# Attended values take their bank before the scores, one more step before the last weights, and a limit of two banks a step

**Profile.** How to read it: one execution, slowest core, us unless ns; L and a number is a source line. 1 busy time by engine, 2 the same in 40 slices (tenths; PEclk the granted TensorE clock), 3 DMA queues, 4 the chain that set the end, 5 groups by cost and what they waited for, 6 DMA issues and landing times.

```text
span 1865.8 us, 27544 instructions
## 1 busy us (share of the span) xinstructions
PE 1753.6 (94%) x9204; PEld 853.6 (46%) x9204; DVE 1156.6 (62%) x2783; ACT 1151.5 (62%) x1554; POOL 891.5 (48%) x811
## 2 busy tenths in 40 slices
PE   5899999999999999999999999999999999999994
PEld 3444454454544445454543445445454444544453
DVE  5465647566475774746657575665656767375757
ACT  3566756666566765666656765666657676566653
POOL 2445445545544544556545454545545465544620
PEclk9899999999999999999999999999999999999997
DMA  5200000100200000010110000001020000000000
GB/s 166 46 13 1 1 12 1 24 12 13 57 1 12 1 18 7 1 35 1 46 24 1 12 1 24 1 1 35 1 57 1 2 1 24 12 1 1 1 12 12
DMA packets 96606, 32.32 MB, mean 17 GB/s; under 512 B 76304, under 2 KB 90704, under 8 KB 96464
## 3 DMA queue, kind: packets, MB, share of 16 engines
q1 hardware_dynamic: 96464, 30.56, 7.8%
HBM read 13.48 MB, written 4.19 MB: 9 GB/s over the span
## 4 chain that ended last, share of the span: by engine, by line
PE 75%; DVE 10%; ACT 7%; issue 5%; POOL 2%; DMA 0%; ACTq 0%; DVEq 0%; POOLq 0%; SPq 0%
PE attended L1290 21%; PE key_scores L1271 19%; PE misc L1200 7%; PE misc L1330 5%; PE max_scores L1249 5%; PE misc L1300 3%; PE misc L1370 2%; DVE relu L1934 2%; ACT relu L1648 2%; PE misc L1361 1%; PE misc L1434 1%; ACT probs L1657 1%; PE misc L1423 1%; PE misc L1205 1%; DVE row_stat L2225 1%
## 5 line engine op out<-in xcount | busy, mean ns | idle before, releaser
L1657 ACT ACTIVATE probs<-key_scores 128x1024 f32<-128x1024 f32 x512 | 524.2, 1024 | 481.0 <-PE key_scores L1271 401.8
L2429 POOL TENSOR_TENSOR prob_sum<-prob_sum,probs 128x512 f32<-128x512 f32 x383 | 491.7, 1284 | 151.3 <-ACT probs L1657 128.7
L1290 PE MATMUL attended<-probs,values 128*64 128x512 f32 x2048 | 557.7, 617 | 0.1
L1934 DVE CUSTOM_DVE_ANT_0 relu<-max_scores,relu 128x512 f32<-128x512 f32 x508 | 330.2, 687 | 330.3 <-PE max_scores L1249 329.2
L1271 PE MATMUL key_scores<-q_high,k_chain 64*128 64x512 f32 x2048 | 460.4, 446 | 13.0 <-ACT probs L1657 12.0
L1271 PEld LDWEIGHTS key_scores<-q_high,k_chain 64*128 64x128 f32 x2048 | 192.8, 185 | 453.2 <-issue 240.2
L1954 DVE TENSOR_TENSOR running_sum<-running_sum,probs 128x512 f32<-128x512 f32 x384 | 266.3, 693 | 11.1 <-ACT probs L1657 3.1
L1648 ACT ACTIVATE relu<-max_scores 128x1024 f32<-128x1024 f32 x254 | 259.0, 1020 | 21.5 <-PE max_scores L1249 15.8
L2425 POOL TENSOR_TENSOR prob_sum<-probs 128x512 f32<-128x512 f32 x64 | 82.1, 1283 | 359.0 <-PE misc L1300 352.3
L1249 PE MATMUL max_scores<-k_max,q_high 64*128 64x512 f32 x1016 | 210.2, 409 | 27.2 <-DVE row_max L1934 19.2
L1271 PE MATMUL key_scores<-q_low,k_chain 64*128 64x512 f32 x1024 | 204.3, 395 | 0.0
(11 more groups left out here) (435 smaller groups left out, 1929.0 us busy)
## 6 DMA issues: line engine op xcount, KB each, us to landing
k_chain<-k_chain SPq DMA_DIRECT2D x32, 256.0 KB, 3.7
shift_row<-row_max SPq DMA_DIRECT2D x512, 0.5 KB, 2.0
buf_a<-in_x SPq DMA_DIRECT2D x8, 512.0 KB, 4.0
k_max<-k_max SPq DMA_DIRECT2D x16, 256.0 KB, 3.4
x_in<-in_x SPq DMA_DIRECT2D x7, 512.0 KB, 4.2
out_x<-buf_b SPq DMA_DIRECT2D x7, 512.0 KB, 3.0
heads_out<-in_qkv_wT SPq DMA_DIRECT2D x1, 1536.0 KB, 10.0
wo<-in_o_wT SPq DMA_DIRECT2D x1, 1024.0 KB, 6.6
```

The lines of the kernel that those rows point to most:

```text
L1290: tensor.matmul(attended[head * HD:(head + 1) * HD, :], values_of(b, g // 2)[:, kt, g % 2 * HD:(g % 2 + 1) * HD], prob_slot(u, kt, head), ...
L1657: scalar.activation(probs[(u * KT + kt) % len(probs)][:, :, :], key_scores[:, :, :], ACT.Exp).then_inc(S["exp"])
L1934: vector.tensor_tensor_reduce(out=relu_of(u, i)[:, head, :], in0=max_area(u, i)[:, head, :], in1=relu_of(u, i)[:, head, :], scale=1.0, sca ...
L2429: gpsimd.tensor_tensor(prob_sum[1][:, :], prob_sum[1][:, :], probabilities, ALU.add).then_inc(S["prob_sum1"])
```

**Starting point.**

| | before |
|---|---|
| time, median of 3 (lowest to highest) | 1867.39 us (1863.63 to 1867.97) |
| the profiled execution: its time / its span | 1867.59 us / 1865.8 us |
| TensorE matmuls busy | 1753.6 us, 94% |
| VectorE busy | 1156.6 us, 62% |
| ScalarE busy | 1151.5 us, 62% |
| GpSimd busy | 891.5 us, 48% |
| granted TensorE clock, mean | 0.983 of full |

**Computes.**

```python
x = x + self_attention(layernorm(x))       # scores 1024 x 1024 for 16 heads, softmax, times the values, o_w
x = x + cross_attention(layernorm(x))      # q = y @ Wq; scores over 64 keys; softmax; times v; @ Wout
x = x + routed_ffn(layernorm(x))           # pick 1 of 64 tiles for each row, a small spline, a layer norm

# the cross-attention
scores = einsum('bhid,bhjd->bhij', q, k) * hd ** -0.5
attn = softmax(where(mask, -inf, scores))
out = einsum('bhij,bhjd->bhid', attn, v).reshape(b, sq, d) @ Wout + bout
```

**Patch.** Three edits, all to the order of the plan. In the loop over the pieces of the cross-attention, `attended2` is put, and takes its bank, before `scores2` of the same step rather than behind it. When the pieces have run out (`n == count`), the tail yields EARLY once, where it did not yield before, so that the last `weights2T` comes one step later. And where the units and preparations have taken two banks of the ring early in a step, the tail doesn't go on early in that step.

```diff
-        self.holder, self.banks = {}, {}
+        self.holder, self.banks, self.taken = {}, {}, 0
...
         self.turn[ring] = (self.turn[ring] + 1) % len(banks)
+        self.taken += ring == "misc"
...
     for n in range(count + 2):
-        if n < count:
-            plan.put_in_bank("scores2", j, n)
         pair_done = n >= 3 and n % 2 == 1
         if pair_done:
             plan.put_in_bank("attended2", j, n - 3)
-        if n != count:
+        if n < count:
+            plan.put_in_bank("scores2", j, n)
+        if n == count:
+
+            yield EARLY
+        else:
             yield ROOM if n < count else LATE
         if pair_done:
             plan.put("out2", j, n - 3)
...
+        taken = plan.taken
         units.go_on_all(EARLY_R)
         prepared = preps.go_on(0, EARLY_R)
         units.go_on_all(EARLY)
         if not prepared:
             preps.go_on(0, EARLY)
-        if not prepared:
+        if not prepared and plan.taken - taken < 2:
             background.go_on(0, EARLY)
```

**Predicted.** The prediction took TensorE, busy 94% of the span, to bound the kernel where the change acts. From 1867.4 us it took 20.8 us of waits and added 4 us given back: 1850.6 us, predicted as 1851, range 1845 to 1861.

**Outcome.** Change in run time: -1.1%.

The kernel takes 1846.01 us after the change (median of 4, 1844.46 to 1849.33), against 1866.93 us before: a ratio of 0.9893, 95% interval 0.9875 to 0.9912, or 21 us less. The profiled execution took 1845.4 us.

A forecast was written before the change was run, and what follows sets the result against it.

The forecast's parts named there:

- An idle stretch taken from TensorE: Where the change acts, TensorE is busy 94% of the span; removing idle time should shorten the run by nearly as much.
- Three kinds of waits in each tail: Tail waits to vanish: transposes behind soft2 9.9 us, query projection behind soft2 3.3 us, last weights2T for GpSimd 7.6 us.
- Attended values give back some 4 us: In the tails, attended2, now unshielded, waits some 0.2 us for p2T of the step before, 21 times, about 4 us.
- One step more shifts later pieces: Each tail's extra step shifts later pieces against the units' own projections, by a microsecond or two in either direction.
- The limit of two banks acts seldom: In the tails' early steps, the limit on banks taken should seldom act; no size was given.
- The way to no gain: attended2 waits 0.7 us at 21 places (15 us), shifted pieces meet 6 us of bank waits: 1867 us or above.
- the sum: Whole-run total: 1867.4 less 20.8 us of removed waits, plus 4 us given back, is 1850.6 us.
- The two expected terms: In the tails: attended2 first removes soft2 waits of 9.9 and 3.3 us; later last weights2T removes 7.6 us for GpSimd.

**Why the prediction was right, and where it was not.**

The kernel went from 1866.9 to 1846.0 us, where 1851 was forecast, within 1845 to 1861. The main cause is the one step more in each tail: alone it took the kernel from 1867.3 to 1849.6 us, 17.7 of the 21 us. TensorE, the engine that bounds the kernel, stands idle less: 91.8 us instead of 112.2 us in a span that is 22.2 us shorter. The parts come from kernels timed one against the next. The tails' pieces behind the cross-attention coming a step later gave 9.9 us, half or somewhat more of it clock. The last weights no longer waiting for GpSimd gave 7.8 us. Attended values ahead of the scores gave 7.4 us with the step there, and nothing without it (1867.4 against 1867.3 us). The limit of two banks took back 3.8 to 5.9 us; these two figures set measurements of different occasions against each other, and the traces place 3.4 to 3.8 us of it. With 3.8 us for the limit, 9.9 + 7.8 + 7.4 - 3.8 = 21.3 us. That this meets the whole is no proof of the parts, since each is the difference to the kernel before it in the row; in another order they would be other numbers.

- *An idle stretch taken from TensorE shortens the run by nearly as much.* Right for both edits to the tail together, wrong for one of them. With attended values first alone, the 13.2 us of waits behind VectorE's `soft2` vanished and the kernel took 1867.4 us against 1867.3 us. In each tail the last weights wait for a chain that ends on GpSimd; TensorE reached them 1.74 us earlier, GpSimd's multiplication began only 0.94 us earlier, and the seven waits grew from 1.1 to 1.9 us each, 7.6 to 13.1 us in all. Behind three of them the clock fell to half. In chunks with no fall of the clock the edit saved 0.7 us; in chunks with a fall more than before it cost 0.9 to 1.2 us.
- *Three kinds of waits in each tail, together 20.8 us, go.* Right: 9.9, 3.3 and 7.6 us are all absent from the trace after. With the step put behind the last weights, so that they still waited for GpSimd, the kernel was 7.8 us slower than with it ahead of them, as the wait of 7.6 us said. Attended values first were put at 9.2 us net and gave 7.4 us.
- *Attended values give back some 4 us by waiting for `p2T`.* Right in size: 0.27 us from start to start at 14 places, 3.8 us. The count was off (14 places, not 21; the third in each tail loses nothing), and the loss at each a little larger.
- *One step more shifts later pieces, by a microsecond or two in either direction.* This is the term that was mis-sized. An added early yield behind the cross-attention, which changes nothing but the place of the later pieces, took the kernel from 1867.3 to 1857.3 us. In the kernel before, a wait of 1.7 us for ScalarE's exponentials came up in three tails, and each time the clock then fell from its upper level, 2.4 GHz, to the lower, 1.2 GHz: four matmuls of the product with the values that take 1.08 us at the upper level took 1.98 us. The three falls cost 8.5 us by the granted clock of their stretches. A step later the wait is 1.2 us and the clock stays up. But the chunks without such a fall gained too, 5.3 of the 12.0 us between the same places of the two profiles, so the clock is a half or somewhat more of the term.
- *The limit of two banks acts seldom.* Right, in two of seven tails; but it was taken to be worth nothing, and it costs 3.8 to 5.9 us. It does spare two waits of 1.7 us, and new ones at the maxima and sums make up for them; what the rest of its cost is stays open.
- *The way to no gain*, attended values waiting 0.7 us at each place and new bank waits of 6 us, did not come about: the longest of those waits was 0.2 us of idle.

So the sum was near because the terms left out, plus 9.9 us for the shift and minus 3.8 us or more for the limit, and the 1.8 us too much for attended values first, partly cancel: 9.9 - 3.8 - 1.8 = 4.3 us of the 4.6 us between the sum and the time. That they do is luck. The two expected terms were well sized; that one of them needs the other was not seen.

On the clock, the Trainium skill ("TensorE: Matmul & The Clock Gate", section "A second HAM failure mode: psum-queue depth-cycling") says of another kernel that brief but frequent idling of TensorE made its clock swing between the two levels. The traces show the swing between the two levels, but each fall behind a single wait: of 1.7 us for ScalarE's exponentials or of 1.9 us for GpSimd, and in the whole change of 2.6 us at the maxima. The waits of 1.2 us at the place of the first kind were followed by a granted clock of 1.00. That shorter idling, if frequent enough, would do it, no run here shows.

**What to carry to other kernels.**

Before adding up waits that lie one behind the other in the same stretch, ask what the next engine in line does when the first wait goes: if its chain does not start earlier, the time comes back at the next wait, and the edit that frees that chain has to be made with it. Where background work is spread over the steps of a bound engine, moving all of it by one step is an experiment of its own, and it should be timed apart from the edit that moves it. Look at the granted clock in short stretches behind every wait of more than a microsecond, since half clock for a few microseconds can cost more than the wait did (3.4 us behind one of 1.7 us), or nothing, where the engine would have waited anyway. And do not take terms timed one after the other for the worth of each edit: here the same edit gave 0 us before another one and 7.4 us behind it.

**What the runs showed of the hardware.**

A single wait of 1.6 to 2.6 us on an engine busy 94% of the time could be followed by half clock, and mostly was not. In the eight profiled executions, between 60 and 1765 us, TensorE had 44 waits of 1.5 us or more and 13 falls of the clock, each at the end of one of them or within 2 us behind it. Which ones went by place, and the length alone does not tell: the wait of 1.7 us for ScalarE's exponentials was followed by a fall six times of six in the two kernels that have it, waits of 1.7 us of `projected2` for VectorE not once in eight, those of 1.9 us for GpSimd five times in fourteen, those of 2.6 us at the maxima once in eight. Why is not shown. Mean granted clock and time went together over the executions of one kernel, that with attended values first and the pieces shifted: 0.986 with 1855.6 us and 0.979 with 1866.1 us. A fall that costs 1.7 us by the granted clock made its chunk 1.5 to 1.6 us longer in two places of that kernel, and no longer at all in another kernel, where later waits took it up. And an engine's busy time hides short waits: the gap before `attended2` read 0.20 us of idle and was 0.27 us from start to start.
